# GpSimd's expansion of the value matrices, started at the twelfth product of hats

**Profile.** How to read it: one execution, slowest core, us unless ns; L and a number is a source line. 1 busy time by engine, 2 the same in 40 slices (tenths; PEclk the granted TensorE clock), 3 DMA queues, 4 the chain that set the end, 5 groups by cost and what they waited for, 6 DMA issues and landing times.

```text
span 112.2 us, 2277 instructions
## 1 busy us (share of the span) xinstructions
PE 94.0 (84%) x946; PEld 72.5 (65%) x946; DVE 66.1 (59%) x131; ACT 46.6 (42%) x102; POOL 22.2 (20%) x17
## 2 busy tenths in 40 slices
PE   6999965072691899999999999999999986989990
PEld 5666643051481688788688786768887854468980
DVE  0570692999999992994791932553333572634222
ACT  5122283022461546967357654254344241712400
POOL 6000473999997000000000000000000000000000
PEclk9999999555559679999999999999999999958999
DMA  3999300000000000000000000000000000000002
GB/s 103 272 308 367 115 0 0 12 6 0 0 6 0 0 0 0 6 0 0 6 0 0 6 0 0 0 6 0 3 6 0 0 0 0 0 6 3 0 0 94
DMA packets 2269, 3.71 MB, mean 33 GB/s; under 512 B 560, under 2 KB 1488, under 8 KB 2256
## 3 DMA queue, kind: packets, MB, share of 16 engines
q1 hardware_dynamic: 2112, 3.20, 8.8%
q10 hardware_dynamic: 144, 0.33, 0.8%
HBM read 3.27 MB, written 0.26 MB: 31 GB/s over the span
## 4 chain that ended last, share of the span: by engine, by line
PE 61%; DVE 6%; ACT 1%; issue 1%
PE bank L761 14%; PE bank L782 9%; PE bank L872 4%; PE bank L863 4%; PE bank L711 4%; PE bank L803 3%; DVE hats L364 3%; PE bank L842 2%; PE bank L900 2%; PE bank L880 2%; PE bank L927 2%; PE bank L908 1%; PE bank L857 1%; PE bank L850 1%; PE bank L914 1%; PE bank L884 1%
## 5 line engine op out<-in xcount | busy, mean ns | idle before, releaser
L761 PE MATMUL bank<-table,hats 128*128 128x128 f32 x144 | 23.4, 316 | 10.3 <-DVE hats L364 6.4
L364 DVE TENSOR_TENSOR hats<-hat_y,hat_x 128x1152 f32<-128x1152 f32 (+2 forms) x17 | 30.8, 1849 | 1.8 <-issue 1.6
L599 ACT COPY wts<-bank 128x512 f32<-128x512 f32 x36 | 19.7, 591 | 22.5 <-PE bank L761 22.5
L761 PEld LDWEIGHTS bank<-table,hats 128*128 128x128 f32 x144 | 18.7, 161 | 13.3 <-DVE hats L364 8.1
L782 PE MATMUL bank<-wts,gn_t 128*32 128x128 f32 x256 | 13.1, 296 | 0.0
L281 POOL TENSOR_TENSOR v_d<-v_t,table 128x1024 f32<-128x1024 f32 x4 | 12.3, 3108 | 0.0
L782 PEld LDWEIGHTS bank<-wts,gn_t 128*32 128x32 f32 x256 | 7.5, 113 | 2.7 <-issue 1.7
L786 PE MATMUL bank<-wts,gn_t 128*32 128x64 f32 x64 | 8.9, 228 | 0.0
L720 PE MATMUL bank<-gn_pad,w_off 128*72 128x256 f32 x36 | 8.5, 390 | 0.1
L259 POOL TENSOR_TENSOR hat_y<-table,off_t 128x576 f32<-128x576 f32 (+1 forms) x3 | 6.1, 2029 | 10.4 <-DVE off_t L485 10.4
L786 PEld LDWEIGHTS bank<-wts,gn_t 128*32 128x32 f32 x64 | 7.4, 117 | 0.1
(11 more groups left out here) (126 smaller groups left out, 132.7 us busy)
## 6 DMA issues: line engine op xcount, KB each, us to landing
table<-in_table SPq DMA_DIRECT2D x1, 724.5 KB, 5.4
q_t<-in_q_t SPq DMA_DIRECT2D x1, 512.0 KB, 5.8
v_t<-in_v_t SPq DMA_DIRECT2D x1, 512.0 KB, 7.0
w<-in_w SPq DMA_DIRECT2D x2, 256.0 KB, 5.1
w_off<-in_w_off ACTq DMA_DIRECT2D x1, 324.0 KB, 3.2
x_in<-in_x SPq DMA_DIRECT2D x2, 128.0 KB, 3.5
out<-y SPq DMA_DIRECT2D x2, 128.0 KB, 1.8
gate_w<-in_gate_w SPq DMA_DIRECT2D x1, 128.0 KB, 6.1
```

Source lines behind the costliest of these rows:

```text
L364: dve.tensor_tensor(out[:, taps], hy[:, taps].unsqueeze(3).broadcast_to([P, n, nr, W]), hx[:, taps].unsqueeze(2).broadcast_to([P, n, nr, W ...
L599: act.copy(wts[:, n % 2, 512 * i:512 * i + 512], ring[f % RING][:]).then_inc(s["evac"], 1)
L761: mm = pe.transpose(ring[f % RING][:, (slot % 4) * P:(slot % 4 + 1) * P], hats_of(mode, u)[:, i * P:(i + 1) * P], ident)
```

**Old kernel.**

| what | value |
|---|---|
| median of 3 runs | 113.7 us (113.05 to 114.17) |
| profiled execution, its own time | 114.0 us |
| span of the profiled execution | 112.2 us, mean granted TensorE clock 0.909 |
| busy: PE, PEld, DVE, ACT, POOL | 94.0, 72.5, 66.1, 46.6, 22.2 us |
| products of hats (L364, DVE) | 17 instructions, 30.8 us; shortest 1.35, longest 3.50 us |
| hat of 576 columns (L346, DVE) | 0.45 us at 36.79 us, 2.60 us at 30.84 us |
| value matrices (L281, POOL) | 4 instructions, 12.3 us, mean 3108 ns |
| first read of `v_d` (L872, PE) | 70.4 us |
| transposes of products 13 to 16 (L761, PE) begin | 58.02, 59.70, 61.52, 64.08 us |

**Reference program.**

```python
# 1. deformable 3x3 convolution of the normalized x: an offset convolution gives (dy, dx)
#    for each tap and position, and the image is sampled bilinearly there
sampled = v00*(1-wy)*(1-wx) + v01*(1-wy)*wx + v10*wy*(1-wx) + v11*wy*wx
x = x + einsum('bckhw,ock->bohw', sampled, w)
# 2. linear attention on t = tokens of x (256 per image, 32 wide), 4 layers of 8 heads
Attn   = einsum('bni,ij,bmj->bnm', Z, Q, Z)
values = einsum('ij,bnj->bni', V, Z)
Z = Z + sum over heads of einsum('bnm,bmi->bni', Attn, values) / n / 8
t = t + Z
# 3. 16 experts that choose their 8 best tokens each: gate, softmax, top 8, pool, GELU layer, scatter
t = t + experts(layernorm(t))
```

**Patch.** GpSimd waits for `prod` to reach 13 before the first of the four multiplications; since the first product counts twice, that is the end of the twelfth product. The wait for the landing of the values stays. Nothing else differs.

```diff
             distance_x(pool, 2)
             distance_y(pool, 2)
             pool.wait_ge(s["qv_in"], 32)
+            pool.wait_ge(s["prod"], 13)
             for l in range(LAYERS):
                 pool.tensor_tensor(v_d[:, l].rearrange("p h (b c) -> p h b c", b=GB),
                                    v_t[:, l].unsqueeze(2).broadcast_to([P, HEADS, GB, C]),
```

**After the run.** New time over old: 0.9505, so faster.

| | before | after |
|---|---|---|
| median of ten runs | 114.59 us (113.05 to 116.10) | 109.13 us (107.64 to 110.20) |
| ratio | | 0.9505, 95% interval 0.9456 to 0.9554 |
| profiled execution: own time, span | 114.0, 112.2 us | 108.24, 106.4 us |
| mean granted TensorE clock | 0.909 | 0.952 |
| transposes of the fifth product begin | 40.03 us | 31.76 us |

The change makes the kernel 5.0% faster. The ratio leaves out executions with a disturbed clock, the medians do not. Starts are read from the timelines of both kernels; the table of the kernel before has 64.08 us for the sixteenth product because the chain view cuts off the 0.07 us by which a matmul overlaps the one ahead of it.

What follows compares the result with a forecast made beforehand. Between 19 and 37 us VectorE's products of hats, slowed by simultaneous GpSimd work, were taken to bound the kernel. 113.7 - 7.5 (early) + 4.5 (4.1 late, 0.4 clock) = 110.7 us, 8 times in 10 between 108.8 and 113.2 us.

Steps and rivals of the forecast that it cites:

- The early gain: Up to the fifth product's transposes near 40 us: 7.5 us won by taking 12.30 us of GpSimd work out of 19-37 us.
- the hedge on the clock: Early stretch, TensorE as limit: 5.8 us won at the low clock, up to 8.7 us with its clock back; 7.5 taken.
- The late loss: Behind the twelfth product: next three products take about 3.5 us each, the last ends near 68.2 us, 4.1 us lost.
- The 0.4 us for a clock that sags in the late gaps: End of the convolution: 0.4 us added to the loss in case TensorE's clock sags in the new gaps.
- the way to a slower kernel: Low clock early wins only some 4 us, late gaps cost 5.5 us: 115.2 us; slower by over 1% had chance 0.08.
- The value matrices: Behind the moved GpSimd work: still ready before their first use at 70.4 us in old time.

**Why the prediction was right in its mechanism and low in its size.**

The prediction was 110.7 us, from 113.7 us: 3.0 us less. Measured were 109.13 us and a ratio of 0.9505, which is 5.6 us.

**The main cause: VectorE no longer waits for GpSimd's operand reads while it is the bottleneck.** GpSimd's four multiplications each kept VectorE waiting 2.15 us (a product 3.50 us instead of 1.35 us, a hat 2.60 us instead of 0.45 us), 8.6 us for the four. With the same four multiplications put back at the old place, beside those at the new one, the time went to 117.3 us and every one of these durations came back to a hundredth of a microsecond. With 11.8 us of memsets in their stead, which only write, the products took 1.34 us, so what is left as the cause is the reading. The Trainium skill's page "SBUF — State Buffer", section "Who interferes with whom", says just that: a VectorE instruction with two SBUF inputs contends with a GpSimd instruction that reads SBUF and not with one that only writes it. It calls the shared pair of ports an exclusive lock. The traces agree: 3.50 us is 1.35 us and one turn of 2.15 us, and an instruction of GpSimd in the same alternation takes 3.47 us instead of 2.3 us. The hat, which has one input, waited a whole turn as well, and the rule on two inputs does not cover that.

**The early gain, put at 7.5 us between bounds of 5.8 and 8.7 us, was 8.27 us** (transposes of the fifth product at 31.76 instead of 40.03 us). The step that was mis-sized is the hedge on the clock: 5.8 us was the estimate for a clock that stays low, 8.7 us for one that comes back early, and with work without a gap from 24.00 us TensorE had the high clock from 29.1 us on. By itself the clock was a small part: with idle matmuls that held it up in the kernel before, the fourth product's transposes still waited for VectorE until 37.28 us, and 1.3 us were won up to the fifth. In the changed kernel its return is part of the gain, and no run holds it down there to price it.

**The late loss, put at 4.1 us, was 3.9 us counted from the fifth product and 4.2 us from the sixth.** VectorE's four last products took 9.47 + 2.59 us instead of 3.88 + 1.35 us, 6.8 us more, and it had some 2.6 us to spare: before, it waited 2.48 us for TensorE in front of a copy between them. That the forecast came so close is in part luck, for two misses nearly cancel: it let the products thirteen to fifteen take 3.5 us each, and the first of them met only part of a turn and took 2.60 us; and it let the sixteenth take its undisturbed 1.35 us, but the multiplications were not over and it took 2.59 us. That the loss is these turns is shown by starting GpSimd's work behind the layer norm instead: the waits vanish, and the last transposes begin 4.8 us earlier, 4.2 us of it from the late stretch. That kernel took 106.6 us, but its ratio to the kernel before, 0.946, is hardly lower than the 0.951 of this change, and their intervals overlap; in its trace a wait of 1.7 us for the second norm and a stretch of low clock of 3.4 us took part of the gain again.

**The 0.4 us for a clock that sags in the late gaps were not needed.** The transposes waited 1.54, 1.54 and 0.82 us, and the granted clock stayed at 1.00 throughout.

**A term of 1.5 us was missing.** In the profiled execution before, the clock sags near the routing to the experts, between 16 and 8 us before the end (a mean of 0.82 and 0.75 over twice 4 us, with TensorE at half clock for 3.4 us of them); after, it does not. The same sag stands in the traces of three of the variants and is absent in the other three, with the same instructions in that part. Five executions of the kernel after have a mean granted clock of 0.937 and take 109.7 us and more; the traced kernel with memsets, which has the sag, has 0.937 too, so it probably came there as well, though no trace of these five was kept. Whether the change makes it rarer or the two profiled executions differ by chance is open: nothing that was run holds that part fixed and varies only its start. The terms together: 3.0 us forecast, 0.77 us more early, 0.17 us less lost late, 0.4 us for the late clock and 1.46 us here make the 5.8 us between the two spans. The Trainium skill's page "TensorE: Matmul & The Clock Gate", section "Why this matters for your kernels", advises against idle gaps between bursts of matmuls. The trace before shows that gaps are not all there is to it: the clock fell with no gap above 0.6 us in the 6 us before, and in the trace after it stayed up behind the same instructions.

**What did not happen:** the way to a slower kernel, a clock that stays low early and falls again late (115.2 us). Neither half of it came. The value matrices were ready at 58.4 us, ahead of their first read at 66.1 us.

**Further back is not always better.** With GpSimd's work begun behind the last product, the products were free again but three steps of the layer norm on eight columns took 2.2 us each instead of 0.17 us; TensorE waited 5.1 us for them, and the kernel took 112.7 us (ratio to the kernel before 0.978, interval 0.941 to 1.015).

**What to carry to other kernels.**

In these traces a GpSimd instruction that reads SBUF cost VectorE up to about its own length for each turn (2.0 to 2.15 us for 2.3 us of work), whatever the size of the VectorE instruction: put such work where VectorE is idle or ahead, and keep it off a chain of tiny VectorE steps above all, where each link can lose a whole turn (2.2 us here for 0.17 us of work). When work is moved rather than removed, price both places: the gain where the engine was the limit (8.3 us), and the loss where it lands, less the slack there (6.8 us of waiting, some 4 us of it felt). Compare VectorE's duration of one shape across the timeline: 1.35 against 3.50 us shows the waiting that no idle column shows.

**What the runs showed of the hardware that was not expected.**

- The waiting is not shared out by size: an instruction on 128x8 elements took 2.27 us beside a multiplication of 128x1024, one on 128x1152 elements 3.50 us; each is its own time (0.17 and 1.35 us) and one turn of 2.10 to 2.15 us.
- One-input hats were stretched too: 2.60 instead of 0.45 us beside multiplications, and by 0.2 to 0.7 us beside memsets of 128x2048, which left the two-input products alone.
- Idle matmuls put first behind the branch began at 25.53 us, where the transposes without them began at 22.8 us: what comes first behind a branch can start 6.9 us after TensorE's last work. The profile names no releaser for it.
- The clock rose at different moments in kernels with the same early code: the fifth product's transposes began at 31.76 us in one and at 31.12 us, 0.64 us sooner, in another whose first product began 0.38 us later.
